# A thirteen-sublayer decoder on one core: where the causal mask, the masked bias and the linear layer's weights are made

### What does this kernel compute?

```python
# sublayer 7: causal attention, 16 heads of 8 features
scores = einsum('bhqd,bhkd->bhqk', q, k) * SCALE + triu(-inf, k=1)
out = einsum('bhqk,bhkd->bhqd', softmax(scores), v)
# sublayer 8: cross attention with a bias and a mask per key
scores = einsum('bhqd,bhkd->bhqk', Q, K) / sqrt(D) + adj
scores = where(mask == 0, -inf, scores)
# sublayer 10: linear attention, 16 heads of 64 features
q = heads(x @ Wq);  f = einsum('hdf,bhld->bhlf', Kq, q)
feats = maximum(concat([softmax(f), softmax(-f)]), 1e-12)
```

### Which lines change?

Causal mask. The tiles `causal_q` and `causal_k` and the mask matmuls of SM and P2 go. A tile `not_yet` (128 x 384, fp32) holds the causal bias; VectorE adds it while it takes the maximum, by the same instruction as for the masked unit. P2's scores are no longer masked; a new step CM on GpSimd sets the P of future keys to zero, two `affine_select`s a head pair, and PA and PV wait for it.

Masked bias. `BY_PE = 2`: TensorE accumulates the bias of both heads, and VectorE's addition, ScalarE's pass in place and the semaphore `biased` go.

Linear layer. `lin_k` becomes a block-diagonal operand, 128 x 128 for two heads, zeros outside the blocks; LC is four steps of four products with 128 rows and 128 columns. The constant `iota_i` and `row_parts` move within `room` to make place. The loads of `select` get a semaphore of their own.

ORDER is rewritten for the new list of 2552 steps. In it the four LC steps stand at 437 to 441, behind the last PV of unit (0,3), LW at 599, twelve steps ahead of the first MH; the zero fill of the scatter buffers (`("LD", "zero")`) moves from 1471, among the causal units, to 1582, among the masked ones.

```diff
-BY_PE = 1
+BY_PE = 2
...
+    "BP": ((POOL, 3.8),), "CM": ((POOL, 0.92),),
+    "LC": ((PE, 0.86), (ACT, 0.6)), "LW": ((SP, 0.1),), "LD": ((SP, 1.0),),
...
     if st[0] == "P2" and st[1] == MASKED:
-        return ((PE, 0.96), (DVE, 0.7), (ACT, 1.0))
+        return ((PE, 1.65), (ACT, 1.0))
...
     if st[0] == "P2" and st[1] == CAUSAL:
-        return ((PE, 0.57), (ACT, 0.76))
+        return ((PE, 0.25), (ACT, 0.76))
     if st[0] == "SM" and st[1] == CAUSAL:
-        return ((PE, 0.57), (DVE, 1.06))
+        return ((PE, 0.25), (DVE, 1.3))
...
+    if k == "CM":
+        return [("P2", *r)]
...
         if k == "PA":
-            return [("P2", a, b, 4 * r[2] + 1), ("V", a, b)]
+            return [("CM" if a == CAUSAL else "P2", a, b, 4 * r[2] + 1), ("V", a, b)]
...
-                    if a == CAUSAL:
-                        for p in range(2):
-                            diagonals = psum(st, p)[:, :].rearrange("p (t s) -> p t s", t=2)[:, :, 0:128]
-                            nc.tensor.matmul(diagonals, identb[:, :], causal_k[:, :].unsqueeze(1).to_broadcast([128, 2, 128]), start=True, stop=False, skip_group_check=True)
...
-                    pe.wait_ge(read["P2"], e + 3)
+                    if a == CAUSAL:
+                        pe.wait_ge(masked, 2 * count[("CM", a, b, 4 * r + 2 * half + 1)])
+                    else:
+                        pe.wait_ge(read["P2"], e + 3)
...
-                    for h in range(4 * q, 4 * q + 4):
-                        last = nc.tensor.matmul(bk[:, (h - 4 * q) * FD:(h - 4 * q + 1) * FD], lraw_w[64 * i:64 * i + 64, w, h, :], lraw_k[64 * i:64 * i + 64, w, h, :], start=True, stop=True)
+                    for h in range(4):
+                        last = nc.tensor.matmul(bk[:, h * 128:(h + 1) * 128], lraw_w[:, w, 4 * q + h, :], lraw_k[:, w, 4 * q + h, :], start=True, stop=True)
...
+            link(nc.gpsimd.memset(not_yet[:, :], 0.0))
+            diagonals = not_yet[:, :].rearrange("p (x s) -> p x s", s=128)[:, 0:3:2, :]
+            link(nc.gpsimd.affine_select(out=diagonals, in_=diagonals, compare_op=ALU.is_ge, fill=NEG, base=0, pattern=[[0, 2], [-1, 128]], channel_multiplier=1))
...
+                elif k == "CM":
+                    for p in range(2):
+                        e = head_no(("P2", *st[1:]), p)
+                        pool.wait_ge(read["P2"], e)
+                        diagonals = P[:, (e - 1) % NBUF_P, 0:S + 128].rearrange("p (x s) -> p x s", s=128)[:, 0:3:2, :]
+                        nc.gpsimd.affine_select(out=diagonals, in_=diagonals, compare_op=ALU.is_ge, fill=0.0, base=0,
+                                                pattern=[[0, 2], [1, 128]], channel_multiplier=-1).then_inc(masked, 1)
...
-                        if a == MASKED:
+                        if a in (CAUSAL, MASKED):
                             for t in range(TPB):
-                                last = V_.tensor_tensor_reduce(out=unused[:, t, :], in0=sc[:, t * S:(t + 1) * S], in1=biasf[:, 0, t * S:(t + 1) * S],
+                                nk = (t + 1) * 128 if a == CAUSAL else S
+                                to_add = biasf[:, 0, t * S:(t + 1) * S] if a == MASKED else not_yet[:, t * 128:t * 128 + nk]
+                                last = V_.tensor_tensor_reduce(out=unused[:, t, 0:nk], in0=sc[:, t * S:t * S + nk], in1=to_add,
...
-                        elif a == CAUSAL:
-                            V_.reduce_max(to[:, 0:1], sc[:, 0:128], AX.X).then_inc(first_max, 1)
-                            V_.reduce_max(to[:, 1:2], sc[:, S:2 * S], AX.X).then_inc(read[k], 1)
...
-                elif k == "P2" and st[1] == MASKED:
-                    e = head_no(st, 1)
-                    if e > NBUF_P:
-                        full(dve, weighs(e - 1 - NBUF_P))
-                    dve.wait_ge(filled[k], e)
-                    V_.tensor_tensor(P[:, (e - 1) % NBUF_P, :], psum(st, 1)[:, :], biasf[:, 1, :], ALU.add).then_inc(biased, 1)
```

More of the change, by code:

```diff
@@ L164, in lanes @@
     out = [[(k, b) for b in range(B) for k in ("DT", "BC", "DZ", "DL")], [("MB", *x) for x in scans], [("MX", *x) for x in scans], [("MC", *x) for x in scans], [("ME", *x) for x in scans],
-           [x for n, b in scans for x in ([("MN", b)] if n == 0 else []) + [("MA", n, b)]], [("LC", w, i, q) for i in range(2) for w in range(2) for q in range(2)] + [("LW",)]]
+           [x for n, b in scans for x in ([("MN", b)] if n == 0 else []) + [("MA", n, b)]], [("LC", w, q) for w in range(2) for q in range(2)] + [("LW",)]]
     out.append([x for a, b in units for x in ([("BIAS", b, 0)] if a == MASKED else []) + [x for h in range(2) for x in [("SM", a, b, HALF * h + i) for i in range(HALF)] + [("MS", a, b, h)]]])
@@ L169, in lanes @@
     out.append([x for a, b in units for x in ([("BIAS", b, 1), ("BP", b)] if a == MASKED else []) + [("P2", a, b, i) for i in range(NPAIR)]])
+    out.append([("CM", CAUSAL, b, i) for b in range(B) for i in range(NPAIR)])
     out.append([x for a, b in units for x in ([("ZV", b, i + NPAIR * p) for i in range(NPAIR) for p in range(2)] if a == SELF_WIDE
@@ L644, in decoder @@
         identb = sb("identb", [128, 128], bf16)
-        causal_q = sb("causal_q", [128, 128], bf16)
-        causal_k = sb("causal_k", [128, 128], bf16)
+        not_yet = sb("not_yet", [128, S + 128])
         earlier = sb("earlier", [128, 128])
@@ L713, in decoder @@
         wx_dt, w_dt, wBC, negA, vecs = small[:, 0:64], small[:, 64:192], small[:, 192:288], small[:, 288:304], small[:, 304:308]
-        row_parts = carve(21, 512).bitcast(bf16)[0:96, :]
+        row_parts = carve(87, 512).bitcast(bf16)[0:96, :]
         ZW = D + 2
@@ L870, in _ @@
                 load(lraw_w[64 * i:64 * i + 64, :, :, :], f"lin_w{i}", lin_loaded)
-                load(lraw_k[64 * i:64 * i + 64, :, :, :], f"lin_k{i}", lin_loaded)
+            load(lraw_k, "lin_k", lin_loaded)
             load(w1s[0], "w1_0", experts_in)
@@ L990, in _ @@
                     full(sp, ("DO", 1, NBLOCK - 1))
-                    load(select, "select", lin_loaded)
-                    load(one_of, "one_of", lin_loaded)
+                    load(select, "select", select_in)
+                    load(one_of, "one_of", select_in)
                 elif st[:2] == ("LD", "ctx"):
@@ L1149, in _ @@
                             last = nc.tensor.matmul(psum(st, p)[:, t * S:t * S + S - q0], QKR[rows, buf, 1, i, t * 128:(t + 1) * 128], QKR[rows, buf, 0, i, q0:S],
-                                                    start=a != CAUSAL and not (a == MASKED and p < BY_PE), stop=True, skip_group_check=True)
+                                                    start=not (a == MASKED and p < BY_PE), stop=True, skip_group_check=True)
                             if t == TPB - 1 and p == 0:
@@ L1305, in _ @@
                     _, b, g = st
-                    pe.wait_ge(masked, count[("LA", b, 2 * g + 1)])
+                    pe.wait_ge(masked, B * NH + count[("LA", b, 2 * g + 1)])
                     finished(pe, ("LV", b, TPB - 1, g // 4))
@@ L1314, in _ @@
                     _, b, r = st
-                    pe.wait_ge(masked, count[("LA", b, 4 * r + 3)])
-                    pe.wait_ge(lin_loaded, 16 * N_LIN + 80 + 32)
+                    pe.wait_ge(masked, B * NH + count[("LA", b, 4 * r + 3)])
+                    pe.wait_ge(select_in, 32)
                     y = psum(("LN", b))
@@ L1449, in _ @@
                             full(act, weighs(e - 1 - NBUF_P))
-                        if st[1] == MASKED and p >= BY_PE:
-                            act.wait_ge(biased, NPAIR * st[2] + st[3] + 1)
-                            nc.scalar.activation(P[:, (e - 1) % NBUF_P, :], P[:, (e - 1) % NBUF_P, :], ACT.Exp, scale=SCALE).then_inc(read[k], 1)
-                            continue
                         act.wait_ge(filled[k], e)
@@ L1533, in _ @@
                 elif k == "LC":
-                    _, w, i, q = st
+                    _, w, q = st
                     full(act, st)
-                    nc.scalar.copy(lraw[:, w, i * 512 + q * 256:i * 512 + (q + 1) * 256], bk[:, 0:256]).then_inc(read[k], 1)
+                    to = lraw[:, w].rearrange("p (i q h f) -> p i q h f", i=2, q=2, f=FD)[:, :, q]
+                    nc.scalar.copy(to, bk[:, :].rearrange("p (h i f) -> p i h f", i=2, f=FD)).then_inc(read[k], 1)
                 elif k == "LV":
@@ L2131 @@
     lin_w = np.stack([w[lin + c].T.reshape(NH, HD, D).transpose(1, 0, 2) for c in ("Wq", "Wk")], axis=1)
-    lin_k = np.stack([w[lin + c].transpose(1, 0, 2) for c in ("Kq", "Kk")], axis=1)
+    one_k = np.stack([w[lin + c].transpose(1, 0, 2) for c in ("Kq", "Kk")], axis=1)
+    lin_k = np.zeros((2 * HD, 2, NH // 2, 2 * FD), f32)
+    lin_k[:HD, :, :, :FD], lin_k[HD:, :, :, FD:] = one_k[:, :, 0:8], one_k[:, :, 8:16]
     wide = w["L1_attn_weight"].reshape(NH, D, D).transpose(1, 0, 2).reshape(D, NH * D)
```

85 lines of the change are left out of this document (36 added, 49 removed).

### What did one profiled run look like?

How to read it: one execution, slowest core, us unless ns; L and a number is a source line. 1 busy time by engine, 2 the same in 40 slices (tenths; PEclk the granted TensorE clock), 3 DMA queues, 4 the chain that set the end, 5 groups by cost and what they waited for, 6 DMA issues and landing times. The chain is left out here.

```text
span 1157.2 us, 24725 instructions
## 1 busy us (share of the span) xinstructions
PE 1069.1 (92%) x8058; PEld 696.8 (60%) x8066; DVE 915.5 (79%) x2313; ACT 696.4 (60%) x1558; POOL 368.2 (32%) x587
## 2 busy tenths in 40 slices
PE   6777888899999999999988988999998999999998
PEld 2455444567777775577543434665666677775676
DVE  7998878977789998767678996326999999967654
ACT  4554668865555558874655554446675666558562
POOL 4465433312221212032233224032474455421010
PEclk9888899999999999999998999999999999999999
DMA  8011233213421242233252333041010010131222
GB/s 252 1 55 56 91 94 103 84 39 119 126 65 60 90 128 80 94 102 120 84 175 62 112 155 113 28 138 45 15 46 2 1 35 27 61 106 49 83 61 60
DMA packets 75788, 93.02 MB, mean 80 GB/s; under 512 B 6536, under 2 KB 60272, under 8 KB 73840
## 3 DMA queue, kind: packets, MB, share of 16 engines
q1 hardware_dynamic: 74640, 89.34, 24.6%
q0 software_dynamic: 1024, 2.10, 0.6%
HBM read 64.25 MB, written 28.67 MB: 80 GB/s over the span
## 5 line engine op out<-in xcount | busy, mean ns | idle before, releaser
L1455 ACT ACTIVATE P<-bank 128x512 f32<-128x512 f32 (+1 forms) x416 | 213.8, 584 | 73.9 <-PE bank L1149 73.0
L1878 DVE TENSOR_REDUCE mx<-bank 128x2 f32<-128x512 f32 x320 | 199.9, 684 | 29.0 <-PE bank L1120 26.0
L1164 PE MATMUL bank<-P,V 128*32 128x256 f32 (+1 forms) x1536 | 102.7, 385 | 1.6 <-ACT P L1452 0.9
L1681 POOL TENSOR_SCALAR rstd<-mv 128x2 f32<-128x2 f32 x56 | 15.7, 280 | 271.2 <-DVE mv L1732 233.4
L1263 PE MATMUL bank<-xT,room 128*128 128x256 f32 x384 | 95.5, 387 | 0.5 <-ACT P L1455 0.5
L1269 PE MATMUL bank<-room 128*128 128x256 f32 x384 | 95.2, 389 | 0.3 <-DVE room L2022 0.2
L1120 PE MATMUL bank<-QKR 48*128 48x256 bf16 (+1 forms) x896 | 82.0, 275 | 12.6 <-DMA QKR<-split_rows 4.4
L1149 PE MATMUL bank<-QKR 50*128 50x256 bf16 (+1 forms) x896 | 81.8, 273 | 3.5 <-ACT P L1455 1.8
L1269 PEld LDWEIGHTS bank<-room 128*128 128x128 f32 x384 | 70.3, 191 | 14.8 <-issue 4.5
L1263 PEld LDWEIGHTS bank<-xT,room 128*128 128x128 f32 x384 | 70.0, 191 | 15.2 <-issue 5.0
L2022 DVE TENSOR_TENSOR room<-room 128x512 f32<-128x512 f32 x96 | 63.9, 710 | 16.0 <-DMA room<-gate_rows 13.7
(11 more groups left out here) (289 smaller groups left out, 2439.8 us busy)
## 6 DMA issues: line engine op xcount, KB each, us to landing
QKR<-split_rows SPq DMA_DIRECT2D x112, 192.0 KB
room<-gate_rows SPq DMA_DIRECT2D x48, 256.0 KB, 3.8
split_rows<-parts SPq DMA_DIRECT2D x56, 192.0 KB, 2.3
split_rows<-parts SPq DMA_DIRECT2D x56, 128.0 KB, 1.9
room<-in_w SPq DMA_DIRECT2D x6, 1024.0 KB, 8.1
room<-in_w SPq DMA_DIRECT2D x3, 2048.0 KB, 8.8
split_rows<-parts SPq DMA_DIRECT2D x56, 64.0 KB, 1.7
room<-in_mask SPq DMA_DIRECT2D x4, 512.0 KB, 5.3
```

Of the source, the lines that this page charges most:

```text
L1164: last = nc.tensor.matmul(bk[32 * j:32 * j + 32, q0:S], V[:, n % 2, t, 8 * half + 4 * r + j, :], P[:, (e - 1 + j) % NBUF_P, t * S:t * S + ...
L1455: nc.scalar.activation(P[:, (e - 1) % NBUF_P, 0:width], psum(st, p)[:, 0:width], ACT.Exp, scale=SCALE).then_inc(read[k], 1)
L1878: V_.reduce_max(to, sc[:, :].rearrange("p (t s) -> p t s", t=TPB), AX.X).then_inc(read[k], 1)
```

### How fast was the old version?

| | |
|---|---|
| median of the runs | 1160.19 us (1158.67 to 1160.96) |
| profiled execution | 1158.98 us |
| span from its first to its last instruction | 1157.2 us |
| mean granted TensorE clock | 0.973 |
| busy: TensorE, weight loads, VectorE, ScalarE, GpSimd | 1069.1, 696.8, 915.5, 696.4, 368.2 us |

### Did it help?

The kernel now needs 1.0% less time.

The changed kernel takes 1149.03 us (median of 4 runs, 1145.17 to 1149.85) where the kernel before takes 1159.43 (1158.32 to 1160.96): ratio 0.9898, 95% interval 0.9862 to 0.9934. The gain is thus some 5 to 10 us, 0.5 to 1%. 1147.3 had been predicted, with a range of 1134 to 1162.

A forecast was written before the change was run, and what follows sets the result against it. In 520 to 720 us TensorE was taken to limit the causal half and VectorE the masked half. Terms -11 - 3 + 1.5 + 0 - 0.4 = -12.9 us gave 1147.3 us, range 1134 to 1162.

The forecast's parts named there:

- The stage, -11: 520 to 720 us, both attention parts together: taken as 11 us shorter, between ends of -24.3 and -4.1.
- -13.7: Causal first half of 520 to 720 us: VectorE's 79.4 us at share 0.92 lasts 86.3, a gain of 13.7.
- +0.2: Masked second half of 520 to 720 us: TensorE's 98.3 us at 0.981 lasts 100.2, a loss of 0.2.
- the masked half only grows: Rival, chance 0.18: masked half's idle is not free, bias matmuls come on top, +13.3 us; kernel 1157.9 us.
- VectorE and the causal maxima: Causal heads: add-and-maximum 0.69 us a head, +9.6 us on VectorE; 145.4 us busy in 520 to 720.
- GpSimd, cost nothing: Causal half: 64 masks of 0.41 us, 26 us more on GpSimd, which has room; no time added.
- The rival's price: Rival, chance 0.13: causal PA and PV wait for masks in GpSimd's queue, +21.3 us; kernel 1168.6 us.
- The rule on shared ports: Expert scalings with two SBUF inputs could be held by GpSimd masks, a few us at most; left out of the sum.
- Feature weights, -3 and +1.5: Linear layer's weight steps moved past the scan: scan stretch 3 us shorter, 1.5 us added after about 140 us.
- Start, -0.4: TensorE's first matmul waits for GpSimd's constants: memset and select replace four mask instructions, -0.4 us, between -0.8 and 0.
- The new order, 0: Whole rewritten step order: same stage sequence, no row prices it, nothing taken outside the stretches priced.
- faster, given 0.78: Whole kernel: chance 0.78 of being faster by more than 0.2%, 2.3 us.

The follow-up runs named there:

- a0: The changed kernel unaltered, timed a second time: 1152.68 us, ratio 0.9954 to the kernel before.
- a4: The changed kernel with its four block-diagonal feature-weight steps put back inside the scan: 1145.99 us, ratio 0.9904 to the kernel before.
- e1: The kernel before, in its own order, with only the second head's bias moved to TensorE: 1167.92 us, ratio 1.008.
- a3: The changed kernel's new order with all three parts undone (old feature-weight steps at the new places): 1167.58 us, ratio 1.0072 to the kernel before.
- e2: The kernel before, in its own order, with only the causal mask changed, GpSimd's masks three steps behind their P2: 1167.06 us, ratio 1.0061.
- e6: The kernel before, in its own order, with both attention parts changed and the linear weights as before: 1171.08 us, ratio 1.0134.
- a6: The changed kernel with each of GpSimd's 64 masks done twice: 1157.86 us, ratio 0.9997 to the kernel before.
- a1_causal_undone: The changed kernel, its order less the CM steps, with the causal mask back on TensorE: 1155.72 us, ratio 0.9969 to the kernel before.
- e4: The kernel before, in its own order, with the feature weights in four block-diagonal steps behind unit (0,3)'s last PV: 1160.43 us, ratio 1.0013.
- a2: The changed kernel in its own order with the second head's bias added by VectorE as before: 1160.23 us, ratio 1.0004 to the kernel before.
- a5: The changed kernel with causal maxima taken by plain maximum over all keys of the block: 1147.1 us, ratio 0.9906 to the kernel before.

### Why was the prediction right?

**The stage, -11.** Measured -9.3 us, and -6.2 and -12.9 in the profiles of a0 and a4. Half by half: first half -14.2 for -13.7. Second half +4.9 for +0.2, the term that was mis-sized. It assumed that TensorE, at 98.3 us of work, closes to 0.981. Measured are 94.94 of 100 with next to no fillers. The stretch from first to last bias matmul grew from 86.1 to 93.1 us, 7.0 of the 21.1 us that were added, so two thirds of them did go into idle and filler time. That is between the forecast and the rival "the masked half only grows", which e1 shows nearly whole (+13.4 for +13.3) in the old order.

**VectorE and the causal maxima.** 0.68 us a head for 0.69; 148.2 us busy in the two halves for 145.4. The first half was taken at 0.92 of VectorE; VectorE was busy 84.19 of 100 us and TensorE 88.25, no engine at its limit, and the half was as short all the same. That -13.7 was met so closely is therefore largely luck: a3 (the order with neither part) has 6.0 us less in that half than before (160.4 against 166.4 us to the first bias matmul), and the causal part, to which the working gave all of the 13.7, took off 2.8 to 7.9. In the second half the order put 17.2 us on (from BP to the silu 114.6, before 97.4) and the bias part took 7 to 10 of them off again, where the working had the order at nothing and the bias part at +0.2.

**GpSimd, cost nothing.** Right for the changed kernel: 64 masks, median 0.408 us, no wait of TensorE. The reason given, 7 to 17 steps between a mask and its reader, holds only narrowly; e2 and e6 show TensorE waiting for masks (5.8 and 5.7 us), and a6 puts the edge at under one more mask for each. The rival's price was read too high: it took the mean of five waits at SPLIT, 3.7 us each, but the one of 8.9 us ends at 534.6 us, ahead of every causal exponential. The three SPLITs that do stand among the masks of the changed kernel waited 1.05, 0.69 and 0 us. The price also left MS out, whose wait for VectorE's maxima is what held the masks in e2.

**The rule on shared ports.** The expert layer's scalings (two SBUF inputs) did get longer, 845 ns in the mean of 520 to 620 us where the kernel before has 683. The same group (busy us, mean ns) in the changed kernel, then in `a1_causal_undone`, which has no masks:

```profile
L2012 DVE TENSOR_TENSOR room<-room 128x512 f32<-128x512 f32 x14 | 11.2, 845 | 4.4 <-DMA room<-gate_rows 4.2
```

```profile
L2011 DVE TENSOR_TENSOR room<-room 128x512 f32<-128x512 f32 x14 | 11.4, 861 | 4.4 <-DMA room<-gate_rows 4.3
```

So most of it is not the masks. The timelines show what ran beside them: in the changed kernel four scalings beside SPLIT's subtractions, and then one beside a mask.

```profile
526.42 3.92 DVE L2012 TENSOR_TENSOR room<-room 128x512 f32<-128x512 f32 x4 [4.20 <-DMA room<-gate_rows]
526.50 2.21 POOL L1689 TENSOR_TENSOR qk<-qk,parts 128x256 f32<-128x256 f32 x2 [6.25 <-ACT parts L1417]
...
549.28 0.90 DVE L2012 TENSOR_TENSOR room<-room 128x512 f32<-128x512 f32 x1
549.61 0.83 POOL L1640 TENSOR_SCALAR_AFFINE_SELECT P<-P 128x256 f32<-128x256 f32 x1
```

In the kernel before, four scalings with nothing beside them take 2.50 us and two such subtractions 1.29: here both engines lose. The three scalings beside masks took 2.31 us for 1.88, and one mask 0.83 for 0.41. Of the 14 x 0.16 = 2.3 us that VectorE lost, SPLIT's instructions account for 1.4, another GpSimd addition for 0.4 and the masks for 0.4. The new order sets these scalings beside SPLIT. The add-and-max with one PSUM input keeps its 0.42 us throughout. Both fit the Trainium skill, page "SBUF — State Buffer", section "Who interferes with whom" (two SBUF inputs contend with a GpSimd instruction that reads SBUF, one does not). What the prediction feared from the rule, masks against scalings, did happen, at 0.4 us, and it had rightly left it out of the sum.

**Feature weights, -3 and +1.5.** The scan ended 4.4 us earlier, near the bound of 4.0, and e4 gives 4.3 for the move alone. But traces of kernels that leave LC as it was (e1, e2, e6) also end the scan 0.4 to 1.5 us early, so a part of the 4.4 can be chance; e4 shows that the gain does not get beyond the first attention, and a4 that the place is indifferent in the new order. What was wrong is the step from a stretch to the end: the prediction read in the earlier trace rows what waits inside 105 to 120 us, and did not ask what is late next. Net of all ahead of the stage was -2.4 where -1.9 was summed (-3, +1.5, -0.4). The LW store landed in 4.4 us with no wait behind it that the trace lists (taken as 0).

**Start, -0.4.** TensorE starts at 5.81 for 6.16, with a memset of 0.42 us, near the middle of its bounds (0.40). But the scan's first instruction starts at 17.3 us for 16.9: nine fillers behind the first projections took 4.05 us where they took 3.38. So it bought nothing.

**The new order, 0.** The step that failed in its reasoning. "No row prices it" was true, and the value is not 0: by itself it costs 8.5 us, and once both parts are in it gains over 20 (e6 against the changed kernel). The rows could have said it: a hand-written order is fitted to durations, and the change takes 21.1 us off TensorE in one half and adds as much in the other, so the old order was likely to be the wrong one. The prediction made the shares of each half from such a fitted order (0.92, 0.981) without saying that it depended on it. It was right because the changed kernel has an order that fits.

**The range** held the measured time with more room than needed above; faster, given 0.78, came true. None of the rivals happened whole; about a third of the second did (+4.9 us between +0.2 and +13.3).

### What carries over to other kernels?

Where the instruction order is fixed, price a change of durations and the order as one thing: here each part in the old order cost 7 to 8 us, the new order without them 8.5, and all together gained 5 to 10. When work is moved to an engine with room, ask how near its result lies to its reader: a mask of 0.41 us held nothing up and a second one did. And follow a gain past its stretch: the 4.3 us at the scan's end were gone 100 us later.

### What did the runs show of the chip?

The granted clock of 560 to 620 us was 0.86 and 0.89 in two executions of the changed kernel and 0.99 in `a4_lc_in_scan`, which has the same instructions there; in the first of these the half took 153.6 us and TensorE started 542 matmuls in that stretch, in a4 148.6 us and 572. Of the eight traces without the mask matmuls six have 0.85 to 0.89 in this stretch, a4 and a5 have 0.99 and 0.97; the six with them have 0.89 to 1.00. So it is lower in most traces without the mask matmuls, and not in all. The changed kernel's gain came out as 10.4 us in one comparison and 6.4 in another. The changed kernel and a2, whose edit touches nothing so early, start their last gelu of the first expert layer at 314.1 and 318.4 us. A single trace of such a kernel gives mechanisms; a difference of under 5 us it does not give. What sets the clock apart in two kernels with the same instructions in a stretch stays open.
